# A state-space block before a mixture of experts: where dt and the skip weight D enter the output product

**Profiler page.** The page is one execution under the profiler, slowest core; times in us unless marked ns, Lnnn a source line. Parts: engine busy times, 40 slices in busy tenths (PEclk is TensorE's granted clock), DMA queues, the critical chain, the costliest instruction groups (busy, mean ns, idle before and its releaser), DMA issues. The chain is left out here.

```text
span 711.0 us, 11204 instructions
## 1 busy us (share of the span) xinstructions
PE 588.2 (83%) x3121; PEld 404.4 (57%) x3121; DVE 469.9 (66%) x1500; ACT 329.5 (46%) x874; POOL 264.7 (37%) x279
## 2 busy tenths in 40 slices
PE   3677889779898978898899779898978553999994
PEld 1334557546675755476566547674756423777772
DVE  1742737878568877866677878568859887455550
ACT  3345755464565444555645464555243000454551
POOL 4123434233434332524334233434242302368754
PEclk9998999899999999999999899999989865999998
DMA  8100200102010301031011102000720621699732
GB/s 297 38 0 1 67 0 2 38 0 70 28 39 0 100 3 35 0 99 37 1 45 55 37 0 81 16 7 0 225 68 1 191 78 33 185 251 287 187 61 26
DMA packets 37376, 47.84 MB, mean 67 GB/s; under 512 B 5460, under 2 KB 32448, under 8 KB 37184
## 3 DMA queue, kind: packets, MB, share of 16 engines
q1 hardware_dynamic: 32320, 40.17, 18.5%
q0 software_dynamic: 4992, 6.97, 5.2%
HBM read 34.63 MB, written 12.88 MB: 67 GB/s over the span
## 5 line engine op out<-in xcount | busy, mean ns | idle before, releaser
L619 PE MATMUL bR<-front 128*128 128x512 f32 x288 | 141.2, 625 | 10.1 <-DVE acc L1438 6.3
L1244 POOL TENSOR_TENSOR xc<-cth,acc 128x512 f32<-128x512 f32 x40 | 50.7, 1267 | 151.6 <-ACT cth L940 151.6
L619 PEld LDWEIGHTS bR<-front 128*128 128x128 f32 x288 | 53.8, 202 | 62.7 <-issue 45.5
L1435 DVE SCALAR_TENSOR_TENSOR acc<-bR,cw,acc 128x511 f32<-128x511 f32 x80 | 59.8, 747 | 41.0 <-ACT acc L932 38.1
L1251 POOL TENSOR_TENSOR sq<-sq 128x256 f32<-128x256 f32 x32 | 23.3, 727 | 113.8 <-ACT sq L1029 113.8
L574 PE MATMUL bY<-xc,dskip_diag 128*128 128x128 f32 x256 | 57.6, 310 | 0.9 <-ACT csT L1005 0.9
L575 PE MATMUL bY<-Wt,xd 128*128 128x128 f32 x256 | 54.0, 296 | 0.0
L574 PEld LDWEIGHTS bY<-xc,dskip_diag 128*128 128x128 f32 x256 | 44.3, 214 | 9.5 <-issue 9.5
L625 PE MATMUL bR<-wout,g 128*128 128x256 f32 x224 | 49.5, 379 | 0.0
L1330 POOL DMA_INDIRECT g<-rows,idxT x32 | 31.7, 992 | 45.4 <-issue 40.9
L1235 POOL TENSOR_TENSOR Wt<-Ex,cbm 128x512 f32<-128x512 f32 x32 | 41.4, 1294 | 17.6 <-issue 13.1
(11 more groups left out here) (268 smaller groups left out, 1341.1 us busy)
## 6 DMA issues: line engine op xcount, KB each, us to landing
rows<-xr SPq DMA_DIRECT2D x8, 640.0 KB, 3.3
front<-in_x SPq DMA_DIRECT2D x8, 512.0 KB, 3.7
xres<-in_x SPq DMA_DIRECT2D x8, 512.0 KB, 6.4
out_y<-yo SPq DMA_DIRECT2D x8, 512.0 KB, 5.1
wgu<-in_w_gate SPq DMA_DIRECT2D x12, 192.0 KB, 4.7
wgu<-in_w_up SPq DMA_DIRECT2D x12, 192.0 KB, 5.1
wdr<-in_w_down SPq DMA_DIRECT2D x12, 192.0 KB, 6.0
front<-in_w_gate SPq DMA_DIRECT2D x10, 192.0 KB, 4.7
```

The source lines that it names most:

```text
L619: last = mm(dst[:], win[:, k, m * P:(m + 1) * P], xnT[:, k, :], start=(k == 0), stop=(k == KD - 1))
L1244: tt(xc[:, par, c], cth[:, n % 2], acc[:, n % 2], ALU.mult).then_inc(xc_ready, 1)
L1435: stt(a[:, k:L], src[:, 0:L - k], cw[:, c, 3 - k:4 - k], a[:, k:L], ALU.mult, ALU.add).then_inc(conv_step, 1)
```

**Old kernel.**

- median of three runs: 714.72 us (707.9 to 716.97)
- the profiled execution's own time: 712.75 us
- its span in the trace: 711.0 us
- busy share of the span: TensorE, its weight loads, VectorE, ACT, Pool: 83%, 57%, 66%, 46%, 37%
- granted TensorE clock, mean: 0.936
- bY from diagonal and x (L574): 256 instructions, 57.6 us busy
- bY from Wt and xd (L575): 256 instructions, 54.0 us busy
- xd from bXT, 128x128 (L1019, ACT): 128 instructions, mean 370 ns
- copy of a bank, 128x512 (L948, ACT): 32 instructions, mean 593 ns
- Wt from Ex and cbm, 128x512 (L1235, Pool): 32 instructions, mean 1294 ns

**Reference program.**

```python
xd = x * dt[..., None]
dA = dt * A
Lmat = jnp.exp(_segsum(dA))                      # decay from token k to token q, k <= q
Y_diag = jnp.einsum('bcqgn,bckgn,bghcqk,bckghp->bcqghp', C_c, B_c, Lmat, xd_c)
decay_states = jnp.exp(A_cs[..., -1:] - A_cs)
states = jnp.einsum('bckgn,bghck,bckghp->bcghnp', B_c, decay_states, xd_c)
# prev: the states carried from chunk to chunk
Y_off = jnp.einsum('bcqgn,bcghnp,bghcq->bcqghp', C_c, prev, jnp.exp(A_cs))
y = (Y_diag + Y_off).reshape(b, L, H, P) + x_ssm * D[:, None]
y = y * lax.rsqrt(jnp.mean(y * y, axis=-1, keepdims=True) + EPS)
out = y * silu(z) @ W_out.T
```

**Patch.** dt no longer scales x. ACT multiplies it into Ex in place (`weigh_steps`, a factor for each row and head), after which Ex serves both Wt and bd; x is copied unscaled with one instruction (`copy_x`). On Pool, `weigh` adds the diagonal matrix of D to Wt in a second instruction, and the diagonal product leaves `back`. In `front` the product to bSEG goes ahead of the transposes of x. ACT takes the last tile's group ahead of `conv_tanh(a, 2)`; Pool takes the root for the second normalisation ahead of `sum_squares(it, par, 0)`; VectorE takes `ln2_out` ahead of `conv(a, 0)`.

```diff
 def front(s, par, j, turned=None):
+                pe.wait_ge(datri_ready, at(s, TILES, j))
+                ... (ex_ready of the tile before)
+                mm(bSEG[:], strict[:], datri[:, b].rearrange("p h q -> p (h q)"),
+                   start=True, stop=True).then_inc(seg_ready, 1)
                 ...
                 for h in range(H):
                     last = tr(bXT[:, h * HD:(h + 1) * HD], xc[:, par, h, tile], ident[:])
                 last.then_inc(xt_ready, 1)
-                pe.wait_ge(datri_ready, at(s, TILES, j))
-                mm(bSEG[:], strict[:], datri[:, b].rearrange("p h q -> p (h q)"),
-                   start=True, stop=True).then_inc(seg_ready, 1)
 def back(s, par, j):
-                    mm(bY[:, h * P:(h + 1) * P], dskip_diag[:, h], xc[:, par, h, tile], start=True, stop=False)
-                    last = mm(bY[:, h * P:(h + 1) * P], xd[:, b, h], Wt[:, b, h], start=False, stop=(j == 0))
+                    last = mm(bY[:, h * P:(h + 1) * P], xd[:, b, h], Wt[:, b, h], start=True, stop=(j == 0))
 ACT: decays
-                act.wait_ge(ex_ready, at(s, TILES, j))
+                act.wait_ge(exd_ready, at(s, TILES, j))
-            def scale_x(s, par, j):
+            def weigh_steps(s, par, j):
+                act.wait_ge(ex_ready, at(s, TILES, j))
+                if j == 0:
+                    act.wait_ge(dt_ready, at(s, 1))
+                for h in range(H):
+                    last = fn(Ex[:, j % 2, h], Ex[:, j % 2, h], ACT.Copy,
+                              scale=dth[:, par, j * H + h:j * H + h + 1])
+                last.then_inc(exd_ready, 1)
+            def copy_x(s, j):
+                act.wait_ge(xt_ready, at(s, TILES, j))
+                ... (y_ready of two tiles before)
+                fn(xd[:, j % 2].rearrange("p h q -> p (h q)"), bXT[:], ACT.Copy).then_inc(xd_ready, 1)
 ACT: iteration, for each tile
-                    scale_x(it, par, 0)
                     seg_exp(it, 0)
+                    weigh_steps(it, par, 0)
+                    copy_x(it, 0)
 ACT: iteration, last tile
                     tap(a, 3)
+                if hasB:
+                    square(it, 2)
+                    seg_exp(it, 3)
+                    weigh_steps(it, par, 3)
+                    copy_x(it, 3)
+                    decays(it, par, 3)
+                if hasA:
                     conv_tanh(a, 2)
 Pool: weigh
-                pool.wait_ge(ex_ready, at(s, TILES, j))
+                pool.wait_ge(exd_ready, at(s, TILES, j))
                 ...
                 tt(Wt[:, b], Ex[:, b], cbm[:, b].rearrange("p (o q) -> p o q", o=1).to_broadcast([P, H, P]),
-                   ALU.mult).then_inc(w_ready, 1)
+                   ALU.mult).then_inc(w_step, 1)
+                pool.wait_ge(w_step, at(s, TILES, j))
+                ...
+                tt(Wt[:, b], Wt[:, b], dskip_diag[:], ALU.add).then_inc(w_ready, 1)
 Pool: iteration
                     weigh(it, 0)
-                    sum_squares(it, par, 0)
                 if hasC:
                     root(it - 1, nwc, vec, ln2_var, ln2_root)
                 if hasB:
+                    sum_squares(it, par, 0)
 VectorE: iteration
-                if hasA:
-                    conv(a, 0)
                 if hasC:
                     ln2_out(c)
                 if hasA:
+                    conv(a, 0)
                     dt_stage(a, ap)
```

More of the change, by code:

```diff
@@ L314, in build @@
         datri_ready, seg_ready, ex_ready = S_("datri_ready"), S_("seg_ready"), S_("ex_ready")
+        exd_ready, w_step = S_("exd_ready"), S_("w_step")
         xt_ready, xd_ready = S_("xt_ready"), S_("xd_ready")
@@ L505, in front @@
                 tile = slice(j * P, (j + 1) * P)
+                pe.wait_ge(datri_ready, at(s, TILES, j))
+                if j > 0:
+                    pe.wait_ge(ex_ready, at(s, TILES, j - 1))
+                elif not isinstance(s, int) or s > 0:
+                    pe.wait_ge(ex_ready, at(s - 1, TILES, TILES - 1))
+                mm(bSEG[:], strict[:], datri[:, b].rearrange("p h q -> p (h q)"),
+                   start=True, stop=True).then_inc(seg_ready, 1)
                 if j == 0:
@@ L512, in front @@
                         pe.wait_ge(xd_ready, at(s - 1, TILES, TILES - 1))
-                        pe.wait_ge(ex_ready, at(s - 1, TILES, TILES - 1))
                         pe.wait_ge(cs_ready, at(s - 1, TILES - 1, TILES - 2))
@@ L516, in front @@
                     pe.wait_ge(xd_ready, at(s, TILES, j - 1))
-                    pe.wait_ge(ex_ready, at(s, TILES, j - 1))
                     pe.wait_ge(bd_ready, at(s, TILES - 1, j - 1))
@@ L567, in back @@
                     pe.wait_ge(g_ready, at(s - 1, TILES, TILES - 1))
-                tile = slice(j * P, (j + 1) * P)
                 pe.wait_ge(w_ready, at(s, TILES, j))
@@ L1007, in copy_c @@
                 last.then_inc(cst_copied, 1)
-            def scale_x(s, par, j):
-                act.wait_ge(xt_ready, at(s, TILES, j))
+            def weigh_steps(s, par, j):
+                act.wait_ge(ex_ready, at(s, TILES, j))
                 if j == 0:
                     act.wait_ge(dt_ready, at(s, 1))
+                for h in range(H):
[4 more added lines that the diff above has]
+                act.wait_ge(xt_ready, at(s, TILES, j))
                 if j >= 2:
@@ L1062, in iteration @@
                     square(it, 0)
-                    scale_x(it, par, 1)
                     seg_exp(it, 1)
+                    weigh_steps(it, par, 1)
+                    copy_x(it, 1)
                     decays(it, par, 1)
@@ L1081, in iteration @@
                 if hasB:
-                    scale_x(it, par, 2)
                     seg_exp(it, 2)
+                    weigh_steps(it, par, 2)
+                    copy_x(it, 2)
                     decays(it, par, 2)
@@ L1094, in iteration @@
                     tap(a, 3)
-                    conv_tanh(a, 2)
                 if hasB:
                     square(it, 2)
-                    scale_x(it, par, 3)
                     seg_exp(it, 3)
+                    weigh_steps(it, par, 3)
+                    copy_x(it, 3)
                     decays(it, par, 3)
+                if hasA:
+                    conv_tanh(a, 2)
                 if hasC:
@@ L1235, in weigh @@
                 tt(Wt[:, b], Ex[:, b], cbm[:, b].rearrange("p (o q) -> p o q", o=1).to_broadcast([P, H, P]),
-                   ALU.mult).then_inc(w_ready, 1)
+                   ALU.mult).then_inc(w_step, 1)
+                pool.wait_ge(w_step, at(s, TILES, j))
+                if j == 0 and not some(s) and s == 0:
+                    pool.wait_ge(skip_made, 1)
+                tt(Wt[:, b], Wt[:, b], dskip_diag[:], ALU.add).then_inc(w_ready, 1)
             def conv_silu(s, par, n):
@@ L1419, in dt_stage @@
                     dve.wait_ge(small_ready, at(s - 2, TILES, TILES - 1))
-                    dve.wait_ge(xd_ready, at(s - 2, TILES, TILES - 1))
+                    dve.wait_ge(exd_ready, at(s - 2, TILES, TILES - 1))
                 link(stt(q(7), q(5), 2.0, q(6), ALU.mult, ALU.add))
```

**Effect.** Run time went up by 1.5%.

The changed kernel takes 723.26 us (median of 4 runs, 720.49 to 725.89) against 714.44 us for the kernel before in the same series: a ratio of 1.0146, with a 95% interval of 1.009 to 1.0203. It is slower, by 8.8 us between the medians; the interval leaves open whether by more or less than 2%.

A forecast was written before the change was run, and what follows sets the result against it. TensorE was taken as busiest, with VectorE ending many of its waits. About 2.7 us an iteration, 16 us over six full ones, plus 2 us for first and last, gave 714.7 - 18 = 697 us, range 682 to 710.

The forecast's parts named there:

- the removed products: TensorE's 128 diagonal products of two instructions, 0.9 us a tile, 28.6 us in all; not all of it shortens the path.
- the second normalisation: VectorE, moved ahead of the first convolution: fills the wait for the tap; with part of tile 1's saving, 2.7 us an iteration.
- ACT's copy: On ACT, one added copy of x of about 0.6 us beside four scaling instructions, inside the waits for cbm.
- Pool's pass: On Pool, one more pass of about 1.3 us a tile, ending before TensorE reaches the tile in the full iterations.
- the segment product: The decays' product, put first on TensorE: fills gaps of 0.7 us that move to the next wait.
- ACT waits for cbm at tiles 1 and 2: ACT waited 2.30 and 3.44 us for the mask product cbm, so its added copy was to lie inside those waits.
- The forecast's way to a slower kernel: ACT's and Pool's longer chain to the weights ends the wait on a quarter of 32 tiles: 727 us; chance slower 0.07.
- keeps its 0.9 us: At tile 3 a dense stretch follows, so the 0.9 us of removed diagonal products stays saved.
- the other tiles' share runs into waits: At tiles 0, 1 and 2 the saving runs into waits that VectorE ends; TensorE comes earlier and stands longer.
- some 1.5 us earlier: VectorE's wait for the tap is filled by the second normalisation, freeing dt, and csT behind it, by that much.
- The frame of the reading: In the eight sequences' iterations TensorE is busy about 61 of every 70 us, but doesn't set every step alone.

**Why the prediction was wrong.**

The forecast was 697 us, 2.5% faster, with a range of 682 to 710 us; measured were 723.26 us, 1.5% slower.

**The main cause: one order that was not priced.** The change moves the last tile's group on ACT ahead of the tanh of the third convolution (conv_tanh(a, 2)). That move alone, put into the kernel before, took 722.92 us against 712.78 us (ratio 1.0161); the changed kernel with that move alone undone took 706.1 us (0.9897), which is 17 of the 26 us between forecast and measurement. The sum of the prediction has terms for the removed products, the second normalisation, ACT's copy, Pool's pass and the segment product, and none for this move. The mechanism is in one iteration's timeline: before, ACT did the tanh, 1.3 us, while it had to wait for VectorE's mask product cbm in any case, and then waited 0.37 us; after, it stood 4.42 us for cbm and did the tanh behind it, ahead of gate_tanh, the tanh of the shared layer's gate. So VectorE started that gate 1.2 us later, measured from TensorE's turn of cs (the decayed C) of tile 3, and Pool's own step of the third convolution came late enough to hold VectorE's group choice (a step of the router behind the gate) for another 0.8 us. Behind these stand the last convolution and the z products, for which TensorE's last projections wait. From the turn of cs to the next iteration it took 17.5 us with the move alone, against 15.5 in five of the six full iterations of the kernel before, and 18.5 us in the changed kernel, against 15.8 to 16.0 with the move undone. Work that filled a wait became work on the path. The forecast had read that ACT waits for cbm at tiles 1 and 2 and concluded that added work hides there; it did not look at tile 3, where the tanh already filled that wait but for 0.37 us.

**Pool's second pass "ends before TensorE reaches the tile" in the full iterations.** Right in the old order: with the tanh put back TensorE waits for the weights once, 1.6 us, and not in a full iteration. Wrong in the change's order: 12.7 us, 8 times. Taking the pass out was worth 1.1% there and 0.2%, not told from nothing, with the order back. But what the pass cost there was not this wait. It ran beside VectorE's two operations on tmp in the group choice, which took 1.49 and 1.38 us instead of 0.42 each, and made that stretch of VectorE 1.0 us longer; TensorE then waited for VectorE once more, 0.54 us, in every full iteration. The forecast's way to a slower kernel, 1.5 us lost at a quarter of the 32 tiles, 727 us, came near the measured time and near the length of the waits (1.6 us in the mean, at one tile of four). That is partly luck: it put them down to longer chains on ACT and Pool alone, and with the order undone or the pass left out the waits all but go (1.6 and 0.8 us in all).

**The diagonal products: tile 3 "keeps its 0.9 us", the other tiles' share runs into waits.** That most of the 28.6 us would run into waits was right: left out alone in the kernel before, without the term D x, they gave 9.7 us between the medians. Where they gave it was the other way round. From the turn of cs of tile 3 to the next iteration that kernel took 15.5 to 16.1 us, the kernel before 15.5 in five of its six full iterations: tile 3 kept nothing, because VectorE's chain sets this stretch, and TensorE, where its clock was high, came earlier and then waited 0.54 us for VectorE. What was gained in the full iterations, 5.7 us by the two traces, was gained ahead of that point, 1.5 to 1.8 us in every second iteration and 0 to 0.7 us in the others. The stretch had looked dense because TensorE and VectorE were nearly level in it. The frame of the reading was off as well: TensorE was busy 58 to 60 of 63.5 to 69 us in an iteration, not 61 of 70.

**The second normalisation ahead of the first convolution, "some 1.5 us earlier".** The direction was right: with this order alone undone the changed kernel was slower still, 727.85 us (1.0227 against 1.0146, with overlapping intervals), 1.1 us in a full iteration by the traces. The way was not as forecast: in the iteration read, ACT's first step of dt came 24.5 us after the iteration's mark, the product of dA with tri that opens it, instead of 25.0, half a microsecond. The four operations that make the normalised rows xr had been moved under Pool's passes and took 3.50 us together instead of 1.37. With Pool's second pass left out xr still took 846 ns in the mean, with the order undone 490 ns: it is the place that slows it. The Trainium skill's page "SBUF — State Buffer", section "Who interferes with whom", says that a vector engine instruction with two SBUF inputs contends with a gpsimd (here Pool) instruction that reads SBUF, and one in a two-port mode with gpsimd at large, where whichever issues first keeps the shared ports for its whole instruction and the other blocks. The traces agree: tmp, with two inputs in SBUF, took 0.42 us beside an idle Pool and 1.49 us when it began 0.08 us behind the start of Pool's 1.29 us pass, while the convolution's operations that read PSUM kept their 0.75 us. In which mode xr ran, no trace shows.

**What remains between 706 us and the forecast 697 us.** The forecast gave each of the six full iterations 2.7 us, 16 us in all, and the first and last together 2 us. By the traces, with the tanh put back the six gain 7.3 us: 2.0 to 3.6 us in the second, fourth and sixth, and nothing in the first, third and fifth, in which VectorE also makes the experts' lists (68.3, 69.0 and 68.8 us, against 67.8, 69.0 and 68.8). Ahead of the turn of cs of tile 3 they gain 8.6 us; from there on they lose 1.3 us, where the forecast had 0.9 us an iteration to keep. Outside the six the kernel loses 1.5 us instead of gaining 2. With Pool's pass left out as well, the part ahead of the first full iteration is 1.9 us shorter and the part behind the last 2.0 us shorter: by these traces, that is where the pass costs time with the old order. Why every second iteration gains next to nothing ahead of tile 3 is open.

TensorE's clock has a small part in this. In the iteration read, TensorE stood 2.95 us for cs of tile 3 with the tanh put back, 2.38 us before; the granted clock of the 4 us from 290 us on was then 0.59, nearer the lower of its two levels (1.2 and 2.4 GHz), where it had been 1.00 before. Two projections took 4.99 us instead of 3.60, and over the span the projections' busy time is 158.1 us instead of 141.2. Little of that is lost time in this stretch. From the start of the last convolution to the next iteration the six took 10.4 to 11.0 us, against 10.4 us at a high clock, 1.7 us more in all, and without the diagonal products TensorE at a high clock waits there for VectorE. That idle time saved from TensorE comes back as a lower clock is what the rows show side by side, not a tested cause.

**What to carry to other kernels.**

Before work on an engine that takes its instructions in order is put behind a wait, see whether it now fills that wait: an instruction that runs while the engine would stand anyway is free, and the same instruction behind the wait delays everything that follows. When a change bundles a new algorithm with several reorderings, price each reordering by itself, in the tile and at the queue position where it stands; a timeline read at the neighbouring tiles doesn't tell it. A stretch in which one engine looks dense can still be set by another that is level with it: work taken from the dense engine then gives nothing (here 0.9 us a tile gave none at tile 3). The longest new wait need not be the costly one; the one that ends last is. And when an operation moves to another engine's busy stretch, look at what that engine holds: its duration there need not be the one on the page before.

**What had not been expected of the hardware.**

VectorE's operations from SBUF to SBUF doubled or tripled beside Pool's passes: xr 457 ns in the mean before and 845 ns after, tmp 418 and 1223 ns, and VectorE was busy 25.7 us more in all with the same 1500 instructions. Which of these holds costs time depends on where it stands: the hold on tmp, on the path, cost 1.0 us an iteration, while xr, with the tanh put back, stayed at 842 ns and the time was 1% under that of the kernel before. And TensorE, with 256 instructions fewer, ran at a lower mean granted clock with the change in place, with or without its tanh order or its Pool pass (0.90 to 0.92 as the median of each kernel's runs, against 0.93 for the kernel before, whose single runs lie between 0.921 and 0.942). With the diagonal products alone taken out it was 0.925 to 0.931, inside that range, so the removed products by themselves don't show it.
